# Slot one-hots in pairs: the permutation of the edges' fields in a four-layer graph network

## The chip, the cores and the metric

One core of a Trainium2 chip runs the whole program. The metric is the device time of one execution in microseconds; lower is better. The kernel before takes 8109.02 us (median of three runs, 8108.78 to 8111.11).

## The reference, cut to what matters

The network has 12500 nodes with 128 features and 200000 edges, sorted by their target node. Four layers follow one another, each with a normalisation in front, and each sums something over the edges into nodes:

```
edge_index = stack([src, dst])
h = max(layernorm(x), 0);  x = x + L0(h, edge_attr, ..., edge_index)       # sum of edge features by dst, then an MLP
h = max(layernorm(x), 0);  x = x + L1(h, edge_attr, src, dst, ...)          # attention over the edges of a node
h = max(layernorm(x), 0);  x = x + L2(h, edge_index, ...)                   # sums by src and by dst
h = max(layernorm(x), 0);  x = x + L3(h, edge_index, edge_weight, ...)      # weighted mean over src of each dst
```

Layers 2 and 3 read the edges in an order other than the given one. So the kernel computes on the chip, before the first layer, a place for every edge in a list that is sorted by groups of source nodes, and moves each edge's fields (a code of its target and source, and its weight) to that place. The change lies in that move.

## The kernel before, in words

The program is a row of stages, each a `Phase` with its own queues for the five engines and a barrier of all engines at its end: constants, lists, cells, rank, bases, **permutation** (`p_perm`, L753 to L838), `p_post`, and then the layers. Nothing of a stage starts before the barrier of the stage in front.

The 200000 edges are cut into 121 chunks of 1664 edges: 128 partitions times 13 blocks (`CT`). The rank stage has left two numbers for each edge, both as bf16 and both written twice side by side: `WPD`, the partition (0 to 127) to which the edge goes inside its chunk, and `LPD`, the slot (0 to 15) there. `FLD` holds each edge's six field pieces in bf16: three pieces of the code and three of the weight, so that the pieces sum up to the exact value.

The permutation is a matrix product for each chunk, and `p_perm` makes its operands on the Vector engine with three instructions a chunk:

- L786 compares a list of slot numbers (`KIB`: each of 0 to 15 written six times, 96 values) with the edge's slot. The result `OH6` has 13 x 96 values in each partition: a one-hot of the slot in which each place stands six times.
- L791 compares 0 to 127 with the edge's target partition: `PIH`, 13 x 128 values, the one-hot that TensorE takes as weights.
- L795 multiplies `OH6` with the six field pieces, read once for each of the 16 slots: `PAY`, 13 x 16 x 6 values, in which only the edge's own slot is not zero.

TensorE then sums 13 products of `PIH` and `PAY` into a PSUM tile of 128 x 96 (L812), so that each field piece lands in its partition and slot. It then makes four small products for the group of each list block (L818), whose one-hot-like operand `OHG` ScalarE makes with a Sign (L830). ScalarE also copies the 128 x 96 tile out (L836). At the end of the stage three reduces (L800) take the group numbers out of PSUM.

The order on the Vector engine is written out by hand: L786, L791, L795 for chunk 0, the same for chunk 1, and so on, 363 instructions. The waits are semaphores: the product waits for its own compare (`h6`), the slot compare for the product two chunks back (`py`, as `OH6` has two buffers), the compare of positions for the TensorE product three chunks back (`mp`, three buffers of `PIH` and of `PAY`); TensorE waits for both operands (`ph`, `py`) and for the PSUM tile four chunks back (`ev`).

Of the kernel before, what the change touches and what calls it, by code (L numbers as in the profile page):

```python
# [7 lines left out]
BF16 = mybir.dt.bfloat16  # L8
F16 = mybir.dt.float16
ALU = mybir.AluOpType  # L10
# [8 lines left out]
CT = 13  # L19
# [6 lines left out]
def gnn(nc, x, src, dst, ea, ew, u, W1, b1, W2, b2, w, w_r, att, loop_w, Ws, bs, Wd, bd_,  # L26
# [46 lines left out]
    NC = max(NN + 132, 12632)  # L73
# [227 lines left out]
    AWD, WPD, LPD = (v.bitcast(BF16).rearrange("p (k d) -> p k d", d=2) for v in (AWP, WP, LP))  # L301
# [4 lines left out]
    YT = AREA[:, 2 * NC + 5300:3 * NC]  # L306
# [446 lines left out]
    def p_perm():  # L753

        p = Phase()
        n = NCK
        y0 = NPC + 4
        PIH = [YT[:, y0 + 832 * i:y0 + 832 * i + 832].bitcast(BF16).rearrange("p (t k) -> p t k", k=128) for i in range(3)]
        y0 += 3 * 832
        OHG = [YT[:, y0 + 256 * i:y0 + 256 * i + 256].bitcast(BF16) for i in range(2)]  # L760
        y0 += 512
        OH6 = [YT[:, y0 + 624 * i:y0 + 624 * i + 624].bitcast(BF16).rearrange("p (t k) -> p t k", k=96) for i in range(2)]
        y0 += 1248
        PAY = [YT[:, y0 + 624 * i:y0 + 624 * i + 624].bitcast(BF16).rearrange("p (t k f) -> p t k f", k=16, f=6)
               for i in range(3)]
        IOG, KI6 = YT[:, y0 + 1872:y0 + 2384], YT[:, y0 + 2384:y0 + 2480]
        KIB = YT[:, y0 + 2480:y0 + 2528].bitcast(BF16)
        assert y0 + 2528 <= NC - 5300
        h6, py, ph, og, mp, mg, ev, io, eg, kb = (p.sem(k) for k in ("h6", "py", "ph", "og", "mp", "mg", "ev", "io", "eg", "kb"))

        @p.on("gpsimd")
        def _(e):
            e.iota(KI6, [[1, 16], [0, 6]], base=0, channel_multiplier=0, allow_small_or_imprecise_dtypes=True).then_inc(kb, 1)
            e.iota(IOG, [[1, 512]], base=0, channel_multiplier=0, allow_small_or_imprecise_dtypes=True).then_inc(io, 1)

        @p.on("vector")
        def _(e):
            e.wait_ge(kb, 1)
            e.tensor_copy(KIB, KI6).then_inc(kb, 1)
            e.wait_ge(kb, 2)  # L780
            fv = FLD.rearrange("p (c t f) -> p c t f", t=CT, f=6)
            for c in range(n):
                k = slice(CT * c, CT * c + CT)
                if c >= 2:
                    e.wait_ge(py, c - 1)
                e.tensor_tensor(OH6[c % 2].rearrange("p t (a d) -> p t a d", d=2),  # L786
                                KIB.rearrange("p (a d) -> p a d", d=2).unsqueeze(1).to_broadcast([128, CT, 48, 2]),
                                LPD[:, k, :].unsqueeze(2).to_broadcast([128, CT, 48, 2]), ALU.is_equal).then_inc(h6, 1)
                if c >= 3:
                    e.wait_ge(mp, c - 2)  # L790
                e.tensor_tensor(PIH[c % 3].rearrange("p t (a d) -> p t a d", d=2),  # L791
                                IOB[:].rearrange("p (a d) -> p a d", d=2).unsqueeze(1).to_broadcast([128, CT, 64, 2]),
                                WPD[:, k, :].unsqueeze(2).to_broadcast([128, CT, 64, 2]), ALU.is_equal).then_inc(ph, 1)
                e.wait_ge(h6, c + 1)
                e.tensor_tensor(PAY[c % 3], OH6[c % 2].rearrange("p t (k f) -> p t k f", f=6),  # L795
                                fv[:, c, :, :].unsqueeze(2).to_broadcast([128, CT, 16, 6]), ALU.mult).then_inc(py, 1)
            for q in range(0, n, 42):
                m = min(42, n - q)
                e.wait_ge(mg, q + m)
                e.tensor_reduce(GQR[:, 4 * q:4 * q + 4 * m], PS[:, 4 + q // 42, 0:12 * m].rearrange("p (k t) -> p k t", t=3),  # L800
                                AX, ALU.add).then_inc(eg, 1)
            e.wait_ge(eg, (n + 41) // 42)

        @p.on("tensor")
        def _(e):
            for c in range(n):
                e.wait_ge(ph, c + 1)
                e.wait_ge(py, c + 1)
                if c >= 4:
                    e.wait_ge(ev, c - 3)  # L810
                for t in range(CT):
                    i = e.matmul(PS[:, c % 4, 0:96], PIH[c % 3][:, t, :], PAY[c % 3][:, t, :, :].rearrange("p k f -> p (k f)"),  # L812
                                 start=(t == 0), stop=(t == CT - 1))
                i.then_inc(mp, 1)
                e.wait_ge(og, c + 1)
                for j in range(4):
                    o = 12 * (c % 42) + 3 * j
                    i = e.matmul(PS[:, 4 + c // 42, o:o + 3], OHG[c % 2][0:99, 128 * j:128 * j + 128],  # L818
                                 DD3[0:99, 3 * c:3 * c + 3], start=True, stop=True, skip_group_check=True)
                i.then_inc(mg, 1)  # L820

        @p.on("scalar")
        def _(e):

            e.wait_ge(io, 1)

            def signs(c):
                if c >= 2:
                    e.wait_ge(mg, c - 1)
                e.activation(OHG[c % 2][0:99, :], IOG[0:99, :], ACT.Sign, bias=LBT[0:99, c:c + 1]).then_inc(og, 1)  # L830
            signs(0)
            for c in range(n):
                if c + 1 < n:
                    signs(c + 1)
                e.wait_ge(mp, c + 1)
                e.activation(PRAW[:, 96 * c:96 * c + 96], PS[:, c % 4, 0:96], ACT.Copy).then_inc(ev, 1)  # L836
            e.wait_ge(ev, n)
        p.run()  # L838
# [2148 lines left out]
    for phase in (p_const, p_lists, p_cells, p_rank, p_bases, p_perm, p_post, p_l0, p_flag, p_l1, p_l1_nodes, p_keys, p_l2f,  # L2987
                  p_l2b, p_l2_nodes, p_l3, p_l3_nodes):
        phase()
# [26 lines left out]
```

## Time and profile before

| what | value |
| --- | --- |
| timed runs, median (range) | 8109.02 us (8108.78 to 8111.11) |
| the profiled execution | 8097.41 us |
| its span, first to last instruction | 8095.7 us |
| busy in the span: TensorE / Vector / ScalarE / GpSimd | 6524.1 / 6098.4 / 3205.9 / 4357.1 us |
| mean granted clock of TensorE | 0.875 |
| the permutation stage | about 517 to 808 us of the span |

Busy time over the whole span is a mean over stages that differ: what an edit is worth is read from the stage in which it lies. A duration in the profile runs from an instruction's start to its end; on one engine the next may start before that end, so a row of instructions can take less than their sum.

### The profile page before, as it was taken

What the parts mean: (1) busy time and instruction counts of PE and PEld (TensorE: products, weight loads), DVE (VectorE), ACT (ScalarE), POOL (GpSimd) and SP (SyncE); (2) the same over time, 40 slices, a digit from 0 to 9 for tenths busy, and PEclk for the clock granted to TensorE, in tenths of its full rate; (3) what the DMA queues carried; (4) which work ended last, traced back from release to release, by engine and by line L of the source; (5) the groups of instructions that cost most, each with busy time, mean ns of one, the idle gap of its engine ahead of it and who ended that gap; (6) DMA issues with size and microseconds to landing.
All of it is one profiled execution on the core that took longest, in us unless ns stands there. A gap on an engine that the chain in (4) does not pass through costs nothing. (4 is left out here: it accounts for less than half of the span.)

```text
span 8095.7 us, 216702 instructions
## 1 busy us (share of the span) xinstructions
PE 6524.1 (81%) x58649; PEld 5543.9 (68%) x59048; DVE 6098.4 (75%) x20027; ACT 3205.9 (40%) x8786; POOL 4357.1 (54%) x5518
## 2 busy tenths in 40 slices
PE   5845687997788888888868978876988884997887
PEld 4845687655566666666667777765977774996775
DVE  7899666776777777777776777767877766887776
ACT  4833332333333333333235520005640005668995
POOL 0000455433777777777534567773667751667771
PEclk8965899999777777877789999998999996999996
DMA  0000676554344444444346877786877764887773
GB/s 25 2 2 1 174 199 182 147 149 130 103 107 106 106 107 106 107 106 106 93 158 246 287 236 208 208 186 216 338 283 208 208 179 136 339 338 208 208 208 117
DMA packets 675773, 1330.39 MB, mean 164 GB/s; under 512 B 123188, under 2 KB 181212, under 8 KB 675256
## 3 DMA queue, kind: packets, MB, share of 16 engines
q1 hardware_dynamic: 454279, 772.63, 28.8%
q0 software_dynamic: 199040, 544.46, 24.9%
q10 hardware_dynamic: 22196, 10.20, 0.4%
q8 instruction: 122, 2.00, 0.1%
q14 instruction: 136, 1.11, 0.0%
HBM read 849.12 MB, written 477.75 MB: 164 GB/s over the span
## 5 line engine op out<-in xcount | busy, mean ns | idle before, releaser
L1218 POOL DMA_INDIRECT GS<-t1d,KI x1564 | 1483.6, 949 | 516.5 <-issue 460.1
L1107 PE MATMUL PS<-w,GS 128*128 128x128 f32 x6128 | 794.4, 283 | 181.2 <-DVE AREA L1041 83.9
L1107 PE MATMUL PS<-w,AREA 128*128 128x128 f32 x6048 | 804.9, 283 | 153.6 <-DVE w L1000 55.8
L1107 PEld LDWEIGHTS PS<-w,GS 128*128 128x128 f32 x6128 | 729.9, 194 | 246.0 <-DVE w L1000 166.6
L1000 DVE TENSOR_TENSOR w<-PS,KI 128x512 f32<-128x512 f32 x964 | 666.6, 691 | 288.9 <-issue 270.5
L1107 PEld LDWEIGHTS PS<-w,AREA 128*128 128x128 f32 x6048 | 720.0, 191 | 238.6 <-DVE w L1000 141.2
L2644 PE MATMUL PS<-AREA 128*128 128x128 bf16 x13392 | 842.2, 220 | 20.6 <-ACT GS L2570 3.8
L2644 PEld LDWEIGHTS PS<-AREA 128*128 128x128 bf16 x13392 | 791.9, 98 | 76.1 <-DVE AREA L2619 5.2
L2619 DVE TENSOR_SCALAR AREA<-PS,w 128x1024 bf16<-128x1024 bf16 x558 | 715.9, 1284 | 159.3 <-DMA w<-dend 80.8
L1294 POOL DMA_INDIRECT keyd<-AREA x482 | 469.1, 973 | 650.6 <-ACT GS L1555 311.9
L2588 POOL TENSOR_TENSOR AREA<-AREA,w 128x192 int32<-128x192 int32 x1116 | 528.3, 504 | 471.9 <-PE PS L2644 293.2
L1760 ACT ACTIVATE w<-PS,w 128x48 f32<-128x48 f32 x1564 | 341.6, 301 | 908.6 <-PE PS L1755 906.7
L2570 ACT ACTIVATE GS<-PS 128x1024 f32<-128x1024 f32 x558 | 571.4, 1024 | 311.9 <-PE PS L2644 300.0
L1812 PE MATMUL PS<-w,XR 128*128 128x128 f32 x3128 | 582.6, 343 | 0.0
L1241 POOL DMA_INDIRECT GS<-xbuf,KI x484 | 462.9, 956 | 180.3 <-issue 110.9
L1806 PE MATMUL PS<-w,GS 128*128 128x128 f32 x3128 | 541.7, 331 | 0.0
L1241 POOL DMA_INDIRECT AREA<-xbuf,KI x480 | 458.9, 956 | 146.2 <-issue 107.5
L1812 PEld LDWEIGHTS PS<-w,XR 128*128 128x128 f32 x3128 | 497.2, 242 | 48.7 <-issue 27.4
L1000 DVE TENSOR_TENSOR w<-PS,XR 128x512 f32<-128x512 f32 x558 | 385.9, 692 | 176.1 <-issue 173.3
L1806 PEld LDWEIGHTS PS<-w,GS 128*128 128x128 f32 x3128 | 513.6, 247 | 0.6
L1107 PE MATMUL PS<-w,XR 128*128 128x128 f32 x3128 | 437.6, 286 | 66.4 <-DVE AREA L1040 58.1
L2808 DVE TENSOR_SCALAR AREA<-PS,IP 128x512 bf16<-128x512 f32 x482 | 361.7, 751 | 113.7 <-PE PS L2846 72.6
(437 smaller groups left out, 13715.5 us busy)
## 6 DMA issues: line engine op xcount, KB each, us to landing
xbuf<-GS SPq DMA_DIRECT2D x558, 512.0 KB
XR<-in_edge_attr SPq DMA_DIRECT2D x780, 256.0 KB
pbuf<-AREA SPq DMA_DIRECT2D x482, 256.0 KB
w<-in_edge_attr SPq DMA_DIRECT2D x87, 512.0 KB
GS<-t1d,KI POOLq DMA_INDIRECT x1564
AREA<-in_edge_attr SPq DMA_DIRECT2D x43, 512.0 KB
AREA<-t2d ACTq DMA_DIRECT2D x121, 64.0 KB
GS<-xbuf,KI POOLq DMA_INDIRECT x484
```

Source lines behind the costliest of these rows:

```text
L1000: return e.tensor_tensor(SEL[s % deep], num.unsqueeze(1).to_broadcast([128, 4, width]), kl.unsqueeze(2).to_broadcast([128, 4, width]), ALU ...
L1107: i = e.matmul(place(s % deep)[:, 0:128], feats(s)[0:m, r, 0:D], SELW[s % deep][0:m, width * r:width * r + 128], start=(r == 0), stop=(r = ...
L1218: e.indirect_dma_start(GS[0:m, s, r, 0:wide], None, table, bass.IndirectOffsetOnAxis(ap=idx[0:m, c:c + 1].bitcast(U32), axis=0)).then_inc( ...
L1241: e.indirect_dma_start(gslot(s), None, buf, bass.IndirectOffsetOnAxis(ap=idx[:, b:b + 1].bitcast(U32), axis=0)).then_inc(ready[s], 16)
L1294: e.indirect_dma_start(keyd, bass.IndirectOffsetOnAxis(ap=SI[:, b:b + 1].bitcast(U32), axis=0), MP[:, 5 * b:5 * b + 5], None).then_inc(sc[ ...
L1806: n = e.matmul(PS[:, 4 + i, 0:128], GS[0:m, s, r, 0:D], LLW[l][0:m, WD * r:WD * r + 128], start=(r == 0), stop=(r == 3))
L1812: n = e.matmul(PS[:, 4 + i, 128:256], EA[0:m, s, r, :], LLW[l][0:m, WD * r:WD * r + 128], start=(r == 0), stop=(r == 3))
L2570: e.activation(OUT[s % 3], PS[:, 3 + 2 * (s % 2):5 + 2 * (s % 2), :], ACT.Copy).then_inc(ev, 1)
L2588: e.tensor_tensor(WTI[s % UN], TABI[:, bass.ds(held[0][s], 192)], ZI[:, 0:1].to_broadcast([128, 192]), ALU.add).then_inc(wt, 1)
L2619: e.tensor_scalar(OHT[s % 3], PS[:, s % 3, :].bitcast(BF16).rearrange("n (k d) -> n d k", d=2), IPB[:, 0:1], None, ALU.is_equal).then_inc( ...
L2644: i = e.matmul(PS[:, 3 + 2 * (s % 2) + d, 128 * r:128 * r + 128], OHT[s % 3][:, d, 128 * r:128 * r + 128], WT[(2 * s + d) % UN][:, 128 * k ...
L2808: e.tensor_scalar(OHT[s % 4], PS[:, s % 4, :], IP[:, 0:1], None, ALU.is_equal).then_inc(oh, 1)
```

## The change

In the permutation stage the slot one-hot holds each slot twice in place of six times, and is called `OHK`. The list `KIB` shrinks from 96 to 32 values, and the first compare from 13 x 96 to 13 x 32. The product writes the same 13 x 16 x 6 values in the same places; it reads them as three pairs of fields, and takes the pair of equal one-hot values three times over, by a step of 0 in its pattern. The tile and the constants lie closer together in memory.

```diff
-        OH6 = [YT[:, y0 + 624 * i:y0 + 624 * i + 624].bitcast(BF16).rearrange("p (t k) -> p t k", k=96) for i in range(2)]
-        y0 += 1248
+        OHK = [YT[:, y0 + 208 * i:y0 + 208 * i + 208].bitcast(BF16).rearrange("p (t k d) -> p t k d", k=16, d=2) for i in range(2)]
+        y0 += 416
...
-        IOG, KI6 = YT[:, y0 + 1872:y0 + 2384], YT[:, y0 + 2384:y0 + 2480]
-        KIB = YT[:, y0 + 2480:y0 + 2528].bitcast(BF16)
-        assert y0 + 2528 <= NC - 5300
+        IOG, KI2 = YT[:, y0 + 1872:y0 + 2384], YT[:, y0 + 2384:y0 + 2416]
+        KIB = YT[:, y0 + 2416:y0 + 2432].bitcast(BF16)
+        assert y0 + 2432 <= NC - 5300
...
-            e.iota(KI6, [[1, 16], [0, 6]], base=0, channel_multiplier=0, allow_small_or_imprecise_dtypes=True).then_inc(kb, 1)
+            e.iota(KI2, [[1, 16], [0, 2]], base=0, channel_multiplier=0, allow_small_or_imprecise_dtypes=True).then_inc(kb, 1)
...
-            e.tensor_copy(KIB, KI6).then_inc(kb, 1)
+            e.tensor_copy(KIB, KI2).then_inc(kb, 1)
...
-                e.tensor_tensor(OH6[c % 2].rearrange("p t (a d) -> p t a d", d=2),
-                                KIB.rearrange("p (a d) -> p a d", d=2).unsqueeze(1).to_broadcast([128, CT, 48, 2]),
-                                LPD[:, k, :].unsqueeze(2).to_broadcast([128, CT, 48, 2]), ALU.is_equal).then_inc(h6, 1)
+                e.tensor_tensor(OHK[c % 2], KIB.rearrange("p (a d) -> p a d", d=2).unsqueeze(1).to_broadcast([128, CT, 16, 2]),
+                                LPD[:, k, :].unsqueeze(2).to_broadcast([128, CT, 16, 2]), ALU.is_equal).then_inc(h6, 1)
...
-                e.tensor_tensor(PAY[c % 3], OH6[c % 2].rearrange("p t (k f) -> p t k f", f=6),
-                                fv[:, c, :, :].unsqueeze(2).to_broadcast([128, CT, 16, 6]), ALU.mult).then_inc(py, 1)
+                e.tensor_tensor(PAY[c % 3].rearrange("p t k (f d) -> p t k f d", d=2),
+                                OHK[c % 2].unsqueeze(3).to_broadcast([128, CT, 16, 3, 2]),
+                                fv[:, c, :, :].rearrange("p t (f d) -> p t f d", d=2).unsqueeze(2).to_broadcast([128, CT, 16, 3, 2]),
+                                ALU.mult).then_inc(py, 1)
```

## Rows read from the trace of the kernel before

**Rows 1.** Busy us (instructions) by stretch, five engines, then granted clock, DMA share, GB/s.

```profile
core 0: us, PE busy (x) PEld busy (x) DVE busy (x) ACT busy (x) POOL busy (x), PEclk, DMA share, GB/s
300.00:350.00 50.00, 43.11 (x776) 39.26 (x774) 44.98 (x78) 43.08 (x139) 0.00 (x0) 1.00 0.01 2
...
600.00:700.00 100.00, 54.16 (x721) 51.71 (x718) 100.00 (x127) 36.20 (x85) 0.00 (x0) 0.50 0.00 1
...
880.00:900.00 20.00, 17.81 (x186) 16.91 (x185) 14.17 (x77) 6.51 (x21) 10.21 (x11) 1.00 0.75 208
```

**Rows 2.** Waits of 516 to 808 us: who waited for whom, total, times, longest.

```profile
PE PS L812 <- DVE AREA L791: 127.4, 117, 1.1
...
PE PS L812 <- DVE AREA L795: 10.4, 4, 7.1
DVE AREA L779 <- POOL AREA L773: 1.8, 1, 1.8
DVE AREA L800 <- PE PS L818: 0.2, 1, 0.2
```

**Rows 3.** Three lines alone: count, min/median/max ns, first and last start, shapes.

```profile
L786 DVE TENSOR_TENSOR AREA<-AREA x121: 791/794/808, 518.1 to 802.9; 128x1248 bf16<-128x1248 bf16 x121
...
L791 DVE TENSOR_TENSOR AREA<-IOB,AREA x121: 1007/1011/1020, 518.8 to 803.6; 128x1664 bf16<-128x1664 bf16 x121
...
L795 DVE TENSOR_TENSOR AREA<-AREA x121: 791/795/802, 519.8 to 804.5; 128x1248 bf16<-128x1248 bf16 x121
```

**Rows 4.** Timeline of one chunk: start us, us, engine, line, operation, count, [idle before].

```profile
700.83 0.79 DVE L786 TENSOR_TENSOR AREA<-AREA 128x1248 bf16<-128x1248 bf16 x1
...
701.01 1.20 PE L812 MATMUL PS<-AREA 128*128 128x96 bf16 x13 [1.09 <-DVE AREA L791]
701.55 1.01 DVE L791 TENSOR_TENSOR AREA<-IOB,AREA 128x1664 bf16<-128x1664 bf16 x1
...
702.01 0.28 PE L818 MATMUL PS<-AREA 99*128 99x3 bf16 x4
702.25 0.25 ACT L836 ACTIVATE AREA<-PS 128x96 f32<-128x96 f32 x1 [1.51 <-PE PS L812]
702.39 0.71 ACT L830 ACTIVATE AREA<-AREA 99x512 bf16<-99x512 f32 x1
702.49 0.80 DVE L795 TENSOR_TENSOR AREA<-AREA 128x1248 bf16<-128x1248 bf16 x1
703.21 0.79 DVE L786 TENSOR_TENSOR AREA<-AREA 128x1248 bf16<-128x1248 bf16 x1
```

**Rows 5.** The rank stage's 768-element compare alone, and in the Vector engine's timeline.

```profile
L536 DVE TENSOR_TENSOR AREA<-IOB,AREA x121: 542/548/559, 104.7 to 450.0; 128x768 bf16<-128x768 bf16 x121
...
399.94 0.34 DVE L551 TENSOR_REDUCE AREA<-PS 128x13 f32<-128x182 f32 x1
400.19 0.55 DVE L536 TENSOR_TENSOR AREA<-IOB,AREA 128x768 bf16<-128x768 bf16 x1
400.66 0.82 DVE L546 TENSOR_TENSOR GS<-AREA,XR 128x1274 f16<-128x1274 bf16 x1
```

**Rows 6.** The rank stage's f32 sums by form: count, busy us, mean ns, idle before.

```profile
L607 DVE TENSOR_TENSOR AREA<-AREA,XR 128x1331 f32<-128x1331 f32 x1 | 1.5, 1546 | 0.0
...
L607 DVE TENSOR_TENSOR AREA<-AREA,GS 128x1210 f32<-128x1210 f32 x1 | 1.4, 1420 | 0.0
```

**Rows 7.** Timeline of the start and the end of the permutation stage.

```profile
517.05 0.44 POOL L773 IOTA AREA<- 128x96 f32 x1 [13.30 <-SPq L133]
...
517.52 0.55 DVE L779 CAST AREA<-AREA 128x96 bf16<-128x96 f32 x1 [1.79 <-POOL AREA L773]
...
806.42 0.29 PE L818 MATMUL PS<-AREA 99*128 99x3 bf16 x4
...
806.74 0.62 DVE L800 TENSOR_REDUCE AREA<-PS 128x148 f32<-128x444 f32 x1 [0.24 <-PE PS L818]
808.33 1.96 POOL L863 MEMSET AREA<- 128x2232 f32 x1 [290.32 <-POOLq L142]
808.37 12.25 DVE L893 TENSOR_REDUCE AREA<-AREA 128x3872 f32<-128x11616 f32 x1 [1.00 <-PEq L142]
```

## The prediction

> **What bounds the kernel now.** The kernel is a row of stages with a barrier between them, so I first looked for the stage that the edit touches and asked which engine sets its length. The table of busy time by stretches shows it: in the permutation stage, about 518 to 807 us, the Vector engine is busy 100.00 us of every 100, TensorE 54, ScalarE 36, and GpSimd and the DMA queues do nothing [rows 1]. The list of waits of that stage says the same from the other side: TensorE waits for the Vector engine chunk after chunk, while the Vector engine's only waits are 1.8 us at the start, for the iota, and 0.2 us at the end [rows 2]. So the stage is one unbroken string of Vector instructions, three to a chunk, 121 chunks, and whatever time leaves that string leaves the stage.
>
> Next I read the three lines by themselves: the compare of the slots (L786) takes 794 ns at the median, the compare of the positions (L791) 1011, the product (L795) 795 [rows 3]. They add up to 2.600 us, but a chunk takes (802.9 - 518.1) / 120 = 2.373 us. The timeline of one chunk explains the difference: each instruction starts some 0.07 us before the reported end of the one in front (0.79 us reported, the next starts 0.72 later; 1.01 against 0.94) [rows 4]. I therefore count differences of duration, in which this overlap cancels.
>
> **The change part by part.** *The slot compare* goes from 13 x 96 = 1248 elements to 13 x 32 = 416, in the same types and with the same innermost pair. Its price follows from L786 and L791, which are the same operation with the same form of operands at two sizes: (1011 - 794) / (1664 - 1248) = 0.5216 ns an element [rows 3], half of the 1.04 ns that an f32 sum takes for one [rows 6], so two elements a cycle. A third compare of that form in an earlier stage, 768 elements, should by this line take 794 - 480 x 0.5216 = 544 ns and takes 548 [rows 5]; so the line holds down to there, within 4 ns. For 416 elements it gives 794 - 832 x 0.5216 = 360 ns. Saved: 0.434 us a chunk. The bounds of what the compare then occupies: 0.36 us if the next instruction doesn't overlap it at all, and 0.25 us, which is what a shorter row in this trace takes up (0.25 from the start of a 182-element reduce at 399.94 to the start of the 768-element compare at 400.19) [rows 5]. The line less the overlap says 0.29, close to the second; I take that. The bounds make the whole saving 44 to 57 us.
>
> *The product* keeps its 1248 elements, its output and its types. Its second operand, the six field pieces, is the same run of six values read once for each of 16 slots, as now, only written as three pairs. What is new is the first operand: the equal pair a is read three times, then the next pair three times. I take 795 ns, as now. No row has exactly this order, but the two halves of it are there at the full rate: the compares read one and the same pair 48 or 64 times before they go to the next one, and the product already reads short runs of three pairs again and again [rows 3]. The bounds: nothing less than 795, since no two-operand row here beats 0.52 ns an element; and 1460 ns at the top, one element a cycle, from the f32 sums of the stage before (1420 ns for 1210 elements, 1546 for 1331, so 1.04 ns an element, and 38 elements more than 1210) [rows 6].
>
> A rule that speaks against this step is in the Trainium skill, "Vector Engine (DVE) Microarchitecture Reference", section "5.2 Measured stream behaviour on trn2": a port keeps its full rate only while it reads at least two neighbouring 4-byte words on an 8-byte boundary before it jumps, and one source that jumps at each element costs 1.73 ns a column in place of 1.054. Were each repeat of a pair such a jump, the product's 624 pairs would cost about 0.42 us more (an estimate from that page's two figures), and 51 of the 52.5 us would be given back: 8107.5. The trace so far speaks against reading it that way: a word read 48 times runs here at 0.52 ns an element, and so do runs of three words, of which by their place in the fields every second begins off an 8-byte boundary [rows 3].
>
> *The order of work and the waits* stay: the compare of positions still stands between the slot compare and the product that needs it. The slot compare now ends 0.36 us after its start and the product starts 0.29 + 0.94 = 1.23 us after it, so its wait is over long before.
>
> *What becomes late next.* The new chunk is 2.373 - 0.434 = 1.939 us. TensorE's work of a chunk runs from 701.01 to 702.01 + 0.28 = 702.29, 1.28 us at a granted clock of 0.50 (1.2 GHz), and ScalarE's is 0.25 + 0.71 = 0.96 us [rows 1, 4]. Both fit into 1.94. The Vector engine waits for TensorE only through the ring of three buffers: the position compare of chunk c needs chunk c-3 multiplied. The multiplication ends about 1.3 us after that chunk's product, the compare starts two chunks and a slot compare later, 2 x 1.939 + 0.29 = 4.2 us. Slack 2.9 us, so no new wait. If that cover were gone and TensorE set the pace, the stage could not go below 1.28 us a chunk, which is still under 1.94.
>
> *The constants before the loop:* the iota and the cast get 32 elements in place of 96. At 1.04 ns an element the cast of 547 ns loses 0.07 us; all of the two rows together, 0.99 us, is the ceiling, and nothing the floor [rows 7]. I take 0.1. *The end* keeps its form: last product, 1.3 us of TensorE, one reduce, the barrier, then the 12.25 us reduce of the next stage [rows 7]. Nothing is prefetched across that barrier, so the rest of the kernel moves forward as a block. TensorE's share in the stage rises from 54% to 1.28 / 1.94 = 66%. If the granted clock rises with it from 0.50 to the 1.00 of the stages in which TensorE is at 86% and more [rows 1], only the last chunk's 1.28 us shortens, by about half: 0.6 us, below what matters.
>
> **The sum.** 121 x 0.434 = 52.5, and 0.1 for the constants: 52.6 us. The profiled execution took 8097.41 us, of which 8095.7 is its span; after: 8044.8. The median of the timed runs, 8109.02, lies 11.6 us above the profiled one, and no part of the change bears on that difference, so it is carried over: 8056.4 us.
>
> **The rivals.**
> *The product falls to one element a cycle* (the slower side). One mechanism, in one place: with the pair repeated, the first operand's pattern is no longer taken two at a time. Price 1460 - 795 = 665 ns a chunk against 434 saved, so 231 x 121 = 28 us slower: 8137. It decides as soon as the product exceeds 1229 ns. For it: three of its operands now are written with four dimensions, (block, slot, field pair, element of the pair), and no operand of the stage's three instructions has more than three before. Against: the output and the fields still lie in one run and fold back to what they are now, the block and slot of the one-hot fold too, and the compares keep the rate with an innermost pair beside operands of another form. The Trainium skill bears on this in the same reference, section "2.1 Why there are multiple struct shapes": the two-tensor form carries three dimensions an operand; after the folding none needs more, and no run here shows what more would cost.
> *The product is slowed in part,* some fraction of a cycle at each repeat: between nothing and 665 ns, at the middle 333 ns. Then 0.101 x 121 = 12 us are left: 8097; the break-even is at 434 / 624 = 0.70 ns a pair. The page's port rule above would be a case of it.
> *The product goes out as three instructions,* one for each pair of fields. Each has 416 elements, 0.29 us from start to start, so 0.87 in place of 0.72: 0.284 x 121 = 34 us gained, 8075.
> *The change does nothing for the stage* because another engine or the ring takes over: against it stand the idle time of TensorE and the slack worked out above. Price 52.6: 8109.
>
> **How the numbers follow.** Forecast 0.80; slowed in part 0.08; one element a cycle 0.06; three instructions 0.04; nothing gained 0.02. The forecast's own range is 8050 to 8066 (the bounds of the compare, and a few us that runs differ by). Up to 8080 it takes in the three instructions and small slowdowns, which leaves out about 0.17. Within 0.2% (16 us, about what a measurement of this kernel tells from no change) lie "nothing gained" and half of "slowed in part", slower lie one element a cycle and its neighbours: faster 0.87, same 0.06, slower 0.07.
>
> **What would show each step.** In the profile after: L786's successor at about 360 ns x121, the position compare at 1011, the product at 795 with 121 instructions; the chunk at 1.94 us; the stage some 236 us long in place of 289; the Vector engine still at 100% with TensorE waiting for it; the stages behind unchanged to a few us. A product over 800 ns, a wait of the Vector engine in the loop, or more than 121 products would make the forecast wrong, each by 121 times its size.

## The result and the profile after

The changed kernel took 8047.59 us, the median of four runs (8041.55 to 8054.57), beside 8108.9 us for the kernel before (8103.95 to 8111.11). The ratio is 0.9926 with a 95% interval of 0.9908 to 0.9943, so the gain is 61 us with an interval of 46 to 75. The forecast was 8056.4, a gain of 52.6, in a range of 8050 to 8080. The direction agrees, and the interval of the gain holds the forecast; the median lies 8.8 us below the forecast and 2.4 us below the range.

The stage itself first. The three Vector lines of the changed kernel, with the columns of [rows 3] (L790 and L794 are L791 and L795 of before):

```profile
L786 DVE TENSOR_TENSOR AREA<-AREA x121: 360/366/374, 516.8 to 749.5; 128x416 bf16<-128x416 bf16 x121
...
L790 DVE TENSOR_TENSOR AREA<-IOB,AREA x121: 1011/1016/1022, 517.1 to 749.8; 128x1664 bf16<-128x1664 bf16 x121
...
L794 DVE TENSOR_TENSOR AREA<-AREA x121: 795/799/804, 518.0 to 750.8; 128x1248 bf16<-128x1248 bf16 x121
```

The slot compare has a median of 366 ns where 360 was forecast, and the product has 799 in one instruction a chunk where 795 was. The number to read is the last one of each row: (749.5 - 516.8) / 120 = 1.939 us a chunk, as forecast to the third place (2.373 before). The product's 4 ns are not a price, as the same is seen on the position compare, which nobody changed, and the chunk doesn't contain them.

The timeline of one chunk and the stretch around it, with the columns of [rows 4] and [rows 1]:

```profile
650.63 0.37 DVE L786 TENSOR_TENSOR AREA<-AREA 128x416 bf16<-128x416 bf16 x1
...
650.81 1.20 PE L813 MATMUL PS<-AREA 128*128 128x96 bf16 x13 [0.66 <-issue]
650.91 1.02 DVE L790 TENSOR_TENSOR AREA<-IOB,AREA 128x1664 bf16<-128x1664 bf16 x1
...
651.85 0.80 DVE L794 TENSOR_TENSOR AREA<-AREA 128x1248 bf16<-128x1248 bf16 x1
...
652.57 0.37 DVE L786 TENSOR_TENSOR AREA<-AREA 128x416 bf16<-128x416 bf16 x1
```

```profile
600.00:700.00 100.00, 66.12 (x877) 63.28 (x878) 100.00 (x156) 44.36 (x103) 0.00 (x0) 0.50 0.01 1
```

The compare now occupies 0.28 us from start to start (forecast 0.29). The Vector engine is still busy 100.00 us of 100, TensorE's idle time between chunks fell from 1.09 to 0.66 us [rows 4], its share rose from 54 to 66%, and its granted clock stayed at 0.50. No new wait appeared: these two are all that the Vector engine waits for inside the stage, as before (columns as in [rows 2]).

```profile
DVE AREA L779 <- POOL AREA L773: 1.7, 1, 1.7
...
DVE AREA L801 <- PE PS L819: 0.2, 1, 0.2
```

The stage behind starts at 754.6 in place of 808.4 [rows 7]:

```profile
754.58 1.96 POOL L864 MEMSET AREA<- 128x2232 f32 x1 [237.87 <-POOLq L142]
754.62 12.25 DVE L894 TENSOR_REDUCE AREA<-AREA 128x3872 f32<-128x11616 f32 x1 [1.00 <-PEq L142]
```

So the changed kernel is 53.8 us ahead by then. Of these, 52.4 lie behind the first slot compare: 52.1 between the first and the last one (284.8 less 232.7), the rest in the last chunk. The other 1.3 us come before it, and nearly all of them before the stage, whose first instruction starts at 517.05 in the kernel before [rows 7] and at 515.88 here; the first experiment finds 1.0 us of such a shift without any edit. From its first instruction to that of the next stage (the MEMSET above) the stage took 808.33 - 517.05 = 291.3 us and takes 754.58 - 515.88 = 238.7: 52.6 us less, which is what the forecast's sum gives. But the spans of the two profiles differ by only 8095.7 - 8050.3 = 45.4 us, and the medians by 61.3. What the rest of the kernel did with the difference is the open question.

### The profile page after: what moved, and what is told of

Read it like the earlier page. It is cut to its first block and busy times, and to the rows that moved or that the text cites. A ratio compares the mean times of both kernels' runs of the same rounds, so it can differ in the third digit from the quotient of the medians.

```text
span 8050.3 us, 216702 instructions
## 1 busy us (share of the span) xinstructions
PE 6524.0 (81%) x58649; PEld 5539.8 (69%) x59048; DVE 6051.1 (75%) x20027; ACT 3208.9 (40%) x8786; POOL 4365.4 (54%) x5518
```

## The experiments

**The kernel before against itself.** No edit.

> The kernel before, unchanged, against itself. Open is why the changed kernel's median fell by 61.3 us where its stage, start to start, lost 52.4. Theory A (the runs scatter): the stages behind the permutation take some us more or less from run to run, so the medians of a few runs differ by several us without any change. Then single runs of this kernel spread over 8 to 14 us, the ratio is 1.000 with an interval of about 0.001, and a second profile of the same code differs from the first by several us in the stages of layer 1 and behind, with the same 2.373 us a chunk. Theory B (the later stages really got faster by 9 us because they start earlier): single runs lie within some 4 us, and the two profiles agree stage by stage to 2 us.

Measured: 8112.69 us over 11 runs (8108.49 to 8117.1) beside 8107.68 over 21 runs (8103.89 to 8116.0), ratio 1.0002 (0.9992 to 1.0011). The 21 runs of one kernel on one chip span 12.1 us, and the two medians of the same code there differ by 5.0. Its profile has a span of 8115.4, 19.7 us more than the first profile of the same code. The rows below show where: one line each of the stage behind the permutation (L893), the start of layer 1 (L2042), the second half of layer 2 (L2562) and the last stage, layer 3's nodes (L2956), first in the first profile of the kernel before, then in this one, where the slot compare stands in front (columns as in [rows 3]).

```profile
L893 DVE TENSOR_REDUCE AREA<-AREA x1: 12253/12253/12253, 808.4 to 808.4; 128x3872 f32<-128x11616 f32 x1
...
L2042 ACT ACTIVATE AREA<-ONE x1: 10728/10728/10728, 2031.1 to 2031.1; 128x12632 f32<-128x12632 f32 x1
...
L2562 ACT ACTIVATE AREA<-XR x150: 399/614/632, 5508.5 to 6851.1; 128x512 bf16<-128x512 f32 x144, 128x256 bf16<-128x256 f32 x6
...
L2956 PE MATMUL PS<-w,ONE x50: 587/1025/1218, 7931.4 to 8075.5; 1*128 1x512 f32 x48, 1*53 1x512 f32 x2
```

```profile
L786 DVE TENSOR_TENSOR AREA<-AREA x121: 801/827/851, 517.1 to 801.8; 128x1248 bf16<-128x1248 bf16 x121
...
L893 DVE TENSOR_REDUCE AREA<-AREA x1: 12252/12252/12252, 807.4 to 807.4; 128x3872 f32<-128x11616 f32 x1
...
L2042 ACT ACTIVATE AREA<-ONE x1: 10730/10730/10730, 2034.0 to 2034.0; 128x12632 f32<-128x12632 f32 x1
...
L2562 ACT ACTIVATE AREA<-XR x150: 400/615/632, 5525.1 to 6867.8; 128x512 bf16<-128x512 f32 x144, 128x256 bf16<-128x256 f32 x6
...
L2956 PE MATMUL PS<-w,ONE x50: 587/1056/1217, 7950.8 to 8095.2; 1*128 1x512 f32 x48, 1*53 1x512 f32 x2
```

The same code is 1.0 us earlier at the end of the permutation, 2.9 us later when layer 0 is done, 16.6 in the second half of layer 2 and 19.4 at the last stage. The permutation loop itself repeats: (801.8 - 517.1) / 120 = 2.373 us again. So the scatter sits in the layers and not in the stage of the edit, which takes 291.3 us in both profiles. What makes it is not shown; layer 1's edges, for one, took 2204.6 us in the first profile and 2211.6 in the second at the same granted clock of 0.78, with the DMA queues at a share of 0.42, and the permutation has next to no transfers [rows 1]. The 1.0 us at the start is there without any edit. Theory A holds in its place and was low in its size for profiles (several us expected, 19.7 found).

A second reading of these rows: the slot compare is reported with 827 ns in place of 794, and the chunk is the same 2.373 us. The reported duration of a Vector instruction can move by 33 ns from one profile of the same code to the next; the distance of the starts doesn't.

**The changed kernel again.** No edit; beside the same runs of before.

> The changed kernel, unchanged, timed again beside the kernel before. Theory A: difference of the medians between 46 and 62 us with its middle near 52.5 (8056), chunk 1.939 us, permutation stage 236 us, and the later stages off from the first profile of the same code by several us. Theory B: 61 us again, and the later stages shorter than before in the same places in both profiles.

Measured: 8055.54 us (8048.8 to 8063.65), ratio 0.9933 (0.992 to 0.9947). The difference of the medians on this chip is 8107.68 - 8055.54 = 52.1 us. The chunk is (749.9 - 517.2) / 120 = 1.939 us. A third sample, on another chip (below, "the changed kernel once more"), gives 8098.53 - 8045.59 = 52.9 us. So the medians' 61 us did not come back, but the intervals of these two ratios (43 to 65 us and 44 to 66) hold 61 as well as 52.5, so the times alone don't choose. The traces do. From the first instruction behind the permutation to the end, the kernel before took 7287.4 and 7308.0 us in its two profiles, the changed kernel 7295.7, 7294.1 and 7288.9 in three: the ranges lie over each other. And in the four experiments below that share a chip the stage ends at 789.4, 795.6, 820.1 and 824.4 us and the rest takes 7292.5, 7289.9, 7287.2 and 7295.8: it doesn't follow the start, as theory B would have it. The stage itself took 291.3 us in both profiles of before and 238.7 in all three of the changed kernel. Theory A holds.

**The product's new order alone.** The one-hot stays six times, the product reads pairs:

```diff
-                e.tensor_tensor(PAY[c % 3], OH6[c % 2].rearrange("p t (k f) -> p t k f", f=6),
-                                fv[:, c, :, :].unsqueeze(2).to_broadcast([128, CT, 16, 6]), ALU.mult).then_inc(py, 1)
+                e.tensor_tensor(PAY[c % 3].rearrange("p t k (f d) -> p t k f d", d=2),
+                                OH6[c % 2].rearrange("p t (k f) -> p t k f", f=6)[:, :, :, 0:2].unsqueeze(3).to_broadcast([128, CT, 16, 3, 2]),
+                                fv[:, c, :, :].rearrange("p t (f d) -> p t f d", d=2).unsqueeze(2).to_broadcast([128, CT, 16, 3, 2]),
+                                ALU.mult).then_inc(py, 1)
```

> Only the product's new reading order: the one-hot still stands six times (compare of 1248 elements), but the product takes the first pair of each six and reads it three times over. Theory A (the order is free, all of the gain is the shorter compare): product 795 to 800 ns, chunk 2.37 us, same time as the kernel before within 5 us. Rival (each repeat of a pair costs): product above 820 ns and the kernel slower than before by 121 times the excess; at the full price of the port rule, 0.42 us, slower by 51 us.

Measured: 8107.19 us over 11 runs beside 8107.68, ratio 0.9998 (0.9989 to 1.0007). The two 1248-element lines:

```profile
L786 DVE TENSOR_TENSOR AREA<-AREA x121: 798/825/843, 519.5 to 804.2; 128x1248 bf16<-128x1248 bf16 x121
...
L795 DVE TENSOR_TENSOR AREA<-AREA x121: 799/825/843, 521.2 to 805.9; 128x1248 bf16<-128x1248 bf16 x121
```

The product's 825 ns would by the letter of the expectation have spoken for the rival. But the compare above it, which is unchanged, has 825 as well, and the chunk is (804.2 - 519.5) / 120 = 2.373 us. The order costs nothing; the expectation's bound was set on a duration where it belonged on the distance of starts. By the rule in the Trainium skill ("Vector Engine (DVE) Microarchitecture Reference", "5.2 Measured stream behaviour on trn2"), read so that each repeat of a pair is a jump, the estimate was 0.42 us more a chunk. The trace doesn't bear that reading out: the chunk is 2.373 us with and without the repeats, so a pair read three times over is no such jump here.

**Each slot once.** The one-hot stands once (the compare writes 13 x 16 values), and the product takes each value six times by an innermost step of 0:

```diff
-                e.tensor_tensor(PAY[c % 3].rearrange("p t k (f d) -> p t k f d", d=2),
-                                OHK[c % 2].unsqueeze(3).to_broadcast([128, CT, 16, 3, 2]),
-                                fv[:, c, :, :].rearrange("p t (f d) -> p t f d", d=2).unsqueeze(2).to_broadcast([128, CT, 16, 3, 2]),
-                                ALU.mult).then_inc(py, 1)
+                e.tensor_tensor(PAY[c % 3], OHK[c % 2].unsqueeze(3).to_broadcast([128, CT, 16, 6]),
+                                fv[:, c, :, :].unsqueeze(2).to_broadcast([128, CT, 16, 6]), ALU.mult).then_inc(py, 1)
```

> The changed kernel with each slot once instead of twice: compare of 208 elements, and the product takes each one-hot value six times by an innermost step of 0. Theory (the pair is what keeps the product at two elements a cycle): compare 252 ns, product near 1460 ns, so a chunk of 0.18 + 0.94 + 1.39 = 2.51 us, 69 us slower than the changed kernel and some 17 us slower than before. Rival (an innermost step of 0 is taken two at a time as well): product 795 ns, chunk 1.83 us, 13 us faster than the changed kernel.

Measured: 8109.44 us (8106.31 to 8115.41) beside 8098.15 (32 runs), ratio 1.0017 (1.0008 to 1.0026): 11 us slower than before, where 17 were expected.

```profile
649.37 1.50 DVE L795 TENSOR_TENSOR AREA<-AREA 128x1248 bf16<-128x1248 bf16 x1
650.74 0.30 DVE L786 TENSOR_TENSOR AREA<-AREA 128x208 bf16<-128x208 bf16 x1
650.91 1.06 DVE L791 TENSOR_TENSOR AREA<-IOB,AREA 128x1664 bf16<-128x1664 bf16 x1
651.85 1.50 DVE L795 TENSOR_TENSOR AREA<-AREA 128x1248 bf16<-128x1248 bf16 x1
```

From start to start the product takes 650.74 - 649.37 = 1.37 us in place of 0.72, and the compare 0.17. The 0.65 us more are about what the prediction's slower rival asked (0.665), and less the 0.068 us that every instruction of this string costs (worked out under "Longer instructions") the product is at 1.04 ns an element, the rate of the f32 sums [rows 6]. The chunk is 2.48 us (2.51 expected). So the slower rival is real, its price was right, and the twofold one-hot is what keeps it away.

**The compare twice.** A second compare of 416 elements in each chunk, into a tile that nobody reads:

```diff
+                e.tensor_tensor(OHX, KIB.rearrange("p (a d) -> p a d", d=2).unsqueeze(1).to_broadcast([128, CT, 16, 2]),
+                                LPD[:, k, :].unsqueeze(2).to_broadcast([128, CT, 16, 2]), ALU.is_equal).then_inc(hx, 1)
```

> The changed kernel with the slot compare of 416 elements issued a second time for each chunk, into a tile of its own that nobody reads. If the compare takes up 0.29 us from start to start, a chunk is 1.94 + 0.29 = 2.23 us and the kernel 35 us slower than the changed one, 17 us faster than before. If a compare this short can't be overlapped and takes its whole 366 ns: 44 us slower than the changed one. Rival (the stage after the change is no longer the Vector engine's, or the true gain is larger than 52): less than 25 us slower.

Measured: 8085.33 us (8080.44 to 8088.65) beside 8098.15, ratio 0.9987 (0.9977 to 0.9996): 13 us faster than before, with an interval of 3 to 19 that holds the 17 expected.

```profile
L787 DVE TENSOR_TENSOR AREA<-AREA x121: 371/442/501, 517.1 to 784.0; 128x416 bf16<-128x416 bf16 x121
```

A chunk is (784.0 - 517.1) / 120 = 2.224 us, 0.285 more than without the second compare, or 34.5 us in all. The string is the stage, and a compare of this length occupies 0.285 us, though it is reported with 442 ns here.

**The slot compare on GpSimd.** The changed kernel with its 416-element compare on GpSimd was expected 34 us faster than the changed kernel.
**Five of thirteen blocks of the product on GpSimd.** GpSimd's queue multiplies blocks 8 to 12 with the same patterns, the Vector engine 0 to 7; TensorE waits for both, and so does the slot compare two chunks later:

```diff
+            for c in range(n):
+                if c >= 3:
+                    e.wait_ge(mp, c - 2)
+                e.wait_ge(h6, c + 1)
+                e.tensor_tensor(PAY[c % 3][:, 8:13]..., OHK[c % 2][:, 8:13]..., fv[:, c, 8:13, :]..., ALU.mult).then_inc(pq, 1)
...
```

> The changed kernel with the product's last 5 of 13 blocks (480 elements) on GpSimd, which is idle in this stage; the Vector engine multiplies 8 blocks (768 elements). Theory (the stage is the Vector engine's string alone): its product takes 0.47 us, a chunk 0.29 + 0.94 + 0.47 = 1.70, 29 us faster than the changed kernel, 82 us faster than before (about 8026), as GpSimd at the 2.49 ns an element of its f32 sums needs 1.2 us. Rivals: GpSimd needs more than 1.7 us and sets the pace (121 times the excess is lost); or the engines slow each other, and the three Vector instructions grow by 0.24 us or more together, so nothing is gained.

Measured: 8119.61 us (8104.61 to 8122.33) beside 8098.15, ratio 1.0024 (1.0014 to 1.0033): slower than before, though the Vector engine has 480 elements less to multiply.

```profile
649.33 1.01 DVE L801 TENSOR_TENSOR AREA<-IOB,AREA 128x1664 bf16<-128x1664 bf16 x1
649.54 1.65 POOL L780 TENSOR_TENSOR AREA<-AREA 128x480 bf16<-128x480 bf16 x1 [0.84 <-DVE AREA L797]
...
650.26 1.35 DVE L805 TENSOR_TENSOR AREA<-AREA 128x768 bf16<-128x768 bf16 x1
...
651.54 0.36 DVE L797 TENSOR_TENSOR AREA<-AREA 128x416 bf16<-128x416 bf16 x1
651.71 1.20 PE L825 MATMUL PS<-AREA 128*128 128x96 bf16 x13 [1.21 <-DVE AREA L805]
651.82 1.01 DVE L801 TENSOR_TENSOR AREA<-IOB,AREA 128x1664 bf16<-128x1664 bf16 x1
```

The position compare keeps its 1.01 us, but the product of 768 elements takes 1.35 us where a compare of that size took 548 ns [rows 5]. It waits for no semaphore of GpSimd's, is reported from 650.26 on and ends 0.42 us after GpSimd's instruction does (649.54 + 1.65 = 651.19). A chunk is 2.498 us.

**Three blocks on GpSimd.** The same with 288 elements there and 960 on the Vector engine.

> The same with 3 of 13 blocks on GpSimd (288 elements, 0.72 us at 2.49 ns an element), 10 on the Vector engine (960 elements, 0.57 us). Theory: chunk 0.29 + 0.94 + 0.57 = 1.80 us, 17 us faster than the changed kernel. If GpSimd is the pace with 5 blocks but not with 3, this one is the faster of the two; if the engines slow each other, the position compare is longer than 1016 ns by as much as GpSimd is busy beside it.

Measured: 8086.94 us (8080.35 to 8096.1), ratio 0.9987 (0.9978 to 0.9996); chunk (790.7 - 518.3) / 120 = 2.270 us, where 1.80 were expected. GpSimd's row with five blocks, then with three:

```profile
L780 POOL TENSOR_TENSOR AREA<-AREA x121: 1646/1653/1722, 519.6 to 819.4; 128x480 bf16<-128x480 bf16 x121
```

```profile
L780 POOL TENSOR_TENSOR AREA<-AREA x121: 1320/1326/1397, 518.3 to 790.7; 128x288 bf16<-128x288 bf16 x121
```

The two runs together give the mechanism a number. Take from each chunk the Vector engine's own start-to-start times (0.285 + 0.936 and 0.068 + 0.5216 ns an element for the product: 0.469 and 0.569). What is left is 0.808 us for 480 elements and 0.480 for 288, that is 1.68 and 1.67 ns an element, with nothing over. GpSimd's own durations agree: they differ by (1653 - 1326) / 192 = 1.70 ns an element and hold some 0.84 us that do not depend on the size, which is about what the position compare still has to run when GpSimd's instruction is reported to start (649.33 + 1.01 - 649.54 = 0.80). That is how it would look if GpSimd's multiplication waited for the position compare and the Vector engine's product then waited for it, each running alone. The order is read from these durations, and the profile's spans of GpSimd are rough; what GpSimd takes with an idle Vector engine was not run. The expected rival held in its second form (the engines slow each other), not by the position compare, as the expectation had it, but by the product behind.

The Trainium skill has a rule for this in "SBUF — State Buffer", section "Who interferes with whom": a Vector instruction with two inputs in SBUF contends with a GpSimd instruction that reads SBUF, and the port pair that they share is "an exclusive lock". The trace agrees: all three Vector instructions here have two inputs in SBUF, and 480 elements on GpSimd cost the string 0.81 us.

**Longer instructions.** What the string still holds beside elements is 0.068 us an instruction: an instruction of 1248 elements takes 0.719 us from start to start, 0.651 of it at 0.5216 ns an element, and one of 416 takes 0.285, less 0.217. Here one slot compare serves four chunks, one position compare and one product two; the position one-hots lie in two other tiles, and TensorE reads them there:

```diff
-            for c in range(n):
+            for g in range((n + 1) // 2):
+                u = g // 2
+                if g % 2 == 0:
+                    m = CT * min(4, n - 4 * u)
...
+                    e.tensor_tensor(OHK[u % 2][:, 0:m], ...16, 2]), LPD[:, 4 * CT * u:4 * CT * u + m, :]..., ALU.is_equal).then_inc(h6, 1)
+                m = CT * min(2, n - 2 * g)
+                k = slice(2 * CT * g, 2 * CT * g + m)
...
+                e.tensor_tensor(PIH[g % 2][:, 0:m]..., WPD[:, k, :]..., ALU.is_equal).then_inc(ph, 1)
...
+                e.tensor_tensor(PAY[g % 2][:, 0:m]..., OHK[u % 2][:, o:o + m]..., fv[:, k, :]..., ALU.mult).then_inc(py, 1)
...
```

> The changed kernel with longer Vector instructions: one slot compare for four chunks, one position compare and one product for two (TensorE takes two chunks at a time, from two buffers in place of three). Theory: in the Vector string each instruction costs 0.07 us beside its elements; of three instructions a chunk 1.25 are left, so 1.75 x 0.068 = 0.12 us a chunk go, 1.94 to 1.82, and 121 x 0.12 = 14 us: 14 us faster than the changed kernel on the same chip. Rivals: no change (the 0.07 us is the drain of the tail and comes back as a longer string, or TensorE's second buffer comes free late and the Vector engine waits), or slower, because TensorE starts two chunks late and the last pair's 2.6 us of TensorE stand at the end of the stage: 1.3 us to set against the 14.

Measured: 8033.47 us (8025.98 to 8036.36) beside 8098.53 for the kernel before, ratio 0.9918 (0.9905 to 0.9932), and beside 8045.59 for the changed kernel on the same chip: 12 us faster than the changed one by the medians. The intervals of the two ratios overlap, so the timing alone doesn't settle it; the trace does.

```profile
649.36 1.02 DVE L788 TENSOR_TENSOR AREA<-AREA 128x1664 bf16<-128x1664 bf16 x1
650.30 1.89 DVE L794 TENSOR_TENSOR XR<-IOB,AREA 128x3328 bf16<-128x3328 bf16 x1
652.10 1.45 DVE L799 TENSOR_TENSOR AREA<-AREA 128x2496 bf16<-128x2496 bf16 x1
653.47 1.89 DVE L794 TENSOR_TENSOR GS<-IOB,AREA 128x3328 bf16<-128x3328 bf16 x1
655.27 1.45 DVE L799 TENSOR_TENSOR AREA<-AREA 128x2496 bf16<-128x2496 bf16 x1
656.64 1.02 DVE L788 TENSOR_TENSOR AREA<-AREA 128x1664 bf16<-128x1664 bf16 x1
```

Four chunks take 656.64 - 649.36 = 7.28 us, 1.82 each, as expected, and the stage from its first compare to the next stage's reduce takes 742.1 - 518.4 = 223.7 us, where the changed kernel on the same chip takes 755.1 - 517.2 = 237.9: 14.2 us less. This is the fastest version of the study.

**The changed kernel once more.** No edit; beside the one above.

> The changed kernel once more, on the same chip as the kernel with the longer instructions, to compare the two directly, and as a third sample of the gain over before: by theory A (52.5 us in the stage and scatter behind it) the difference of the medians lies between 46 and 58 us, by theory B at 61.

Measured: 8045.59 us (8033.58 to 8050.35) beside 8098.53, ratio 0.9933 (0.9919 to 0.9946), a difference of 52.9 us. Theory A.

## Why the prediction missed its range, point by point

*What bounds the stage:* confirmed. The Vector string is at 100.00% before and after, and what is put into it (a second compare, 34.5 us) or taken out of it (14.2 us by longer instructions) comes out at the end of the stage.

*The slot compare:* 360 ns and 0.434 us a chunk were worked out. The chunk went from 2.373 to 1.939 us, 0.434. The line through two sizes of the same operation was the right tool, and differences of duration the right quantity.

*The product at its old price:* confirmed by the chunk and, by itself, by the experiment with the order alone (2.373 us, ratio 0.9998). The sign that the prediction named for it, a product over 800 ns, was badly chosen: the second profile of the changed kernel reports 825 ns, and the chunk there is 1.939 us all the same. The slower rival's price is real, as the single one-hot shows (1.37 us from start to start), but the change stays clear of it.

*No new wait, TensorE at 66%, clock unmoved:* as read from the rows. The half a microsecond set aside for a higher clock was not needed.

*The step that failed is the carry-over from the profiled execution to the median, and with it the range.* The prediction put it so: the median "lies 11.6 us above the profiled one, and no part of the change bears on that difference, so it is carried over", and it left for the runs "a few us that runs differ by". Both rest on treating a difference of 11.6 us as a constant. Measured, the median of the changed kernel lies 4.4 us below its profiled execution (8051.95) and not 11.6 above it, which is 16.0 us less than was carried over; and that execution is 7.2 us longer than the forecast 8044.8, as the rest of the kernel behind the stage took 7295.7 us in place of 7287.4, where the prediction had it move forward as a block. The two together are the 8.8 us.

Both are scatter: 21 runs of one kernel on one chip span 12.1 us, 32 runs on a second chip 15.0 us, and the medians of the kernel before differ by chip too, 8107.68 on one, 8098.15 and 8098.53 on two others. The first profile of before, 8097.41, fits the second kind, its timed runs (8103.95 to 8111.11) the first. The four runs of the changed kernel fall into two pairs, 8051.95 and 8054.57, 8041.55 and 8043.22, 11 us apart. Set beside the changed kernel's medians on two of these chips (8055.54 and 8045.59), that looks like two pairs from two kinds of chip against a kernel before that was timed on one. This is argued and not shown, since the chip of those first runs is not on record, and five runs of the changed kernel on one chip span 14.9 us, on another 16.8, more than these four do. What is shown is that the medians on one and the same chip differ by 52.1 us on the first and 52.9 on the second, and that in the traces the stage gave 52.6 us each time.

So the stage's 52.5 us in the sum were right in size, and the term that was too small is the allowance for runs. The bounds of the compare put the low end of the forecast at 8109 - 57 = 8052 us, so the range down to 8050 leaves some 2 us for runs that differ, against 12 to 17 us between single runs on one chip and about 10 between the medians of chips. The prediction had the hint in hand: a profiled execution 11 us below the lowest of three timed runs could be a low sample as well as an offset of profiling, and its own 8044.8 us would then have been a fair low end. The later profiles show that it is no offset: they came out at 8117.1 beside a median of 8112.69, and at 8050.83 beside 8055.54. That the median fell on the low side of the sum is chance, or the mix of chips, as far as the runs show, and nothing that the edit does.

## What to carry to other kernels

When a stage is one engine's unbroken string, price an edit by the distance of starts and not by the reported durations: the first repeated here to 0.001 us a chunk, the second moved by 30 ns between profiles of the same code. Then ask what the total is measured against: repeat the unchanged kernel first, and make the range at least as wide as its runs are, even where the edited stage is known to a tenth of a microsecond. And if two-byte operands have to be repeated in a two-input Vector instruction, store the pair and repeat the pair: in this product a step of 0 outside the pair cost nothing, and a step of 0 innermost took 1.37 us in place of 0.72.

## What the runs showed of the hardware that was not expected

- GpSimd was idle in the stage, and still no help: its multiplication of bf16 values cost the Vector string 1.67 ns an element, as if the two engines' two-input instructions had run one after the other. Moving 480 elements, worth 0.25 us on the Vector engine, cost 0.81.
- The median time of one unchanged program differs by 10 us (0.12%) between chips and by 5.0 us between two samples on one chip. Two profiles of it differ by 19.7 us, all of it in the layers and none in the permutation, which took 291.3 us in both.
- TensorE stayed at a granted clock of 0.50 (1.2 GHz) through the whole permutation stage at 51% busy (each slot once, 600 to 700 us), 54% (before) and 66% (after) alike; it was at 1.00 in stretches where it was busy for 86% and more [rows 1].
- The compares and products of the string, with 208 to 1664 bf16 elements, took 0.068 us and 0.5216 ns an element from start to start (0.177, 0.285, 0.719 and 0.936 us). The position compare, the same in all versions with single chunks, kept its 0.935 us, while its reported median went from 1011 to 1093 ns between the profiles.
